# Attention stage: next tile's projection chunks issued one head pair later

## What was changed

Six of the seven chunks are issued one pair later, and the seventh, `qT_tr`, after phase 2 of the last pair, just ahead of the multiplication by Wproj. No chunk is issued ahead of pair 0. The chunks themselves and all else are the same.

```diff
-            sched = {0: [0], 1: [1], 2: [3], 3: [4], 4: [5], 5: [2], 6: [6]}                 if INTERLEAVE else {}
+            sched = {1: [0], 2: [1], 3: [3], 4: [4], 5: [5], 6: [2]} if INTERLEAVE else {}
...
                         pair_phase2(prev[0], prev[1])
                     prev = (c, heads)
                 pair_phase2(prev[0], prev[1])
-                if not INTERLEAVE:
+                if INTERLEAVE:
+                    if len(kvq) > 6:
+                        kvq[6]()
+                else:
                     for chunk in kvq:
                         chunk()
```

## The program it belongs to

```python
x = x + _layernorm(_L0_attn_ref(_layernorm(x), Wq, Wkv, Wproj))
x = x + _layernorm(_L0_ffn_ref(_layernorm(x), w1, b1, w2, b2))

def _L0_attn_ref(x, Wq, Wkv, Wproj):         # 16 heads, 4 KV heads, head size 64
    q = x @ Wq.T
    k, v = split(x @ Wkv.T)
    q = q / (norm(q) + EPS); k = k / (norm(k) + EPS)
    q = q * cos + rotate_half(q) * sin; k = k * cos + rotate_half(k) * sin
    mask = (cols <= rows) & (cols > rows - 512)
    attn = softmax(where(mask, q @ k.T / 8, -inf))
    return (attn @ v) @ Wproj.T

def _L0_ffn_ref(x, w1, b1, w2, b2):           # 1024 -> 4096 -> 1024
    return relu(x @ w1 + b1) @ w2 + b2
```

## The kernel as it stood

| | |
|---|---|
| time, median of 2 runs | 4753.25 us |
| the profiled execution | 4753.69 us, span of its slowest core 4752.1 us |
| spans of the 8 cores | 4738.6 to 4752.1 us |
| mean granted TensorE clock of that core | 0.699 |
| busy: PE, DVE, ACT | 2692.7 us (57%), 1748.1 us (37%), 1261.4 us (27%) |
| chain that ended last: PE, DVE, issue, ACT, DMA | 44%, 24%, 12%, 8%, 4% |
| PE in slices 1 to 25 of 40, in tenths | 2445455455544445455455544 and then 6 to 7 |

### Profiler output for the unedited kernel

One profiled execution on the slowest core, in us unless ns is written; L12 is line 12 of the kernel. 1 busy time (PEld: TensorE's weight loads), 2 busy tenths in 40 slices (PEclk: granted clock), 3 DMA queues, 4 the chain that ended last, 5 costly groups with the idle time before them and its releaser, 6 DMA issues.

```text
span 4752.1 us, 50431 instructions; the slowest of 8 cores (4738.6 to 4752.1 us)
## 1 busy us (share of the span) xinstructions
PE 2692.7 (57%) x15808; PEld 1292.4 (27%) x15808; DVE 1748.1 (37%) x4530; ACT 1261.4 (27%) x4001; POOL 9.4 (0%) x21
## 2 busy tenths in 40 slices
PE   2445455455544445455455544777677776667776
PEld 1122233233322123233223332222222222222222
DVE  2333333333333333333333332333433333333333
ACT  1344344344433344344344441000000000000000
POOL 0000000000000000000000000000000000000000
PEclk7665565555555565565665566888888888888888
DMA  7000000000000000000000013000000000000000
GB/s 130 18 10 10 18 10 10 18 10 10 10 18 10 18 10 10 18 10 10 18 10 10 10 32 67 18 18 18 18 27 18 18 18 18 18 18 18 18 18 18
DMA packets 20724, 93.13 MB, mean 20 GB/s; under 512 B 2336, under 2 KB 2352, under 8 KB 19056
## 3 DMA queue, kind: packets, MB, share of 16 engines
q1 hardware_dynamic: 18432, 67.12, 4.1%
q0 software_dynamic: 2032, 22.79, 2.9%
HBM read 78.89 MB, written 33.55 MB: 24 GB/s over the span
## 4 chain that ended last, share of the span: by engine, by line
PE 44%; DVE 24%; issue 12%; ACT 8%; DVEq 6%; DMA 4%; ACTq 2%; SPq 0%; POOL 0%; POOLq 0%
PE psO L711 6%; DVE sb_aT L573 6%; PE ptr L679 5%; DVEq L794 5%; PE psX L711 5%; DVE sb_hT L683 5%; PE pjq L365 4%; PE pjq L631 4%; PE psAV L591 3%; PE ptr L563 3%; DMA sb_xt<-x 3%; PE psE L693 2%; DVE sb_st L253 2%; PE pjq L304 2%; ACT sb_junk L515 2%
## 5 line engine op out<-in xcount | busy, mean ns | idle before, releaser
L563 PE MATMUL ptr<-sb_ident,sb_E 128*128 128x128 bf16 x2240 | 304.3, 289 | 709.1 <-DVE sb_aT L573 698.8
L683 DVE TENSOR_SCALAR sb_hT<-ptr,sb_b1f 128x128 bf16<-128x128 bf16 x1024 | 290.7, 284 | 522.7 <-PE ptr L679 521.9
L679 PE MATMUL ptr<-sb_ident,sb_hT 128*128 128x128 bf16 x1024 | 232.4, 227 | 410.8 <-DVE sb_hT L683 243.5
L276 PE MATMUL ptr<-sb_ident,sb_ln 128*128 128x128 bf16 x512 | 64.8, 307 | 637.2 <-DVE sb_ln L270 592.3
L563 PEld LDWEIGHTS ptr<-sb_ident,sb_E 128*128 128x128 bf16 x2240 | 187.5, 124 | 808.2 <-issue 801.7
L591 PE MATMUL psAV<-sb_aT,sb_VR 128*64 128x128 bf16 x2240 | 330.9, 306 | 82.5 <-DVE sb_aT L573 82.5
L573 DVE COPY sb_aT<-ptr 128x640 bf16<-128x640 bf16 (+4 forms) x720 | 263.4, 366 | 243.0 <-PE ptr L563 218.5
L679 PEld LDWEIGHTS ptr<-sb_ident,sb_hT 128*128 128x128 bf16 x1024 | 100.9, 99 | 752.5 <-issue 752.5
L693 PE MATMUL pjq<-sb_warena,sb_lt 128*128 128x512 bf16 x1024 | 297.4, 393 | 1.3 <-DVE sb_lt L282 1.3
L711 PE MATMUL psO<-sb_warena,sb_hT 128*128 128x512 bf16 x1024 | 283.0, 445 | 0.0
L262 ACT ACTIVATE sb_st<-sb_st,sb_epsc 128x1 f32<-128x1 f32 x128 | 37.7, 294 | 911.6 <-DVE sb_st L258 911.6
(11 more groups left out here) (124 smaller groups left out, 4387.1 us busy)
## 6 DMA issues: line engine op xcount, KB each, us to landing
sb_xt<-x SPq DMA_DIRECT2D x32, 512.0 KB, 4.1
sb_warena<-w POOLq DMA_DIRECT2D x8, 2048.0 KB, 47.3
x1s<-sb_x1t SPq DMA_DIRECT2D x32, 512.0 KB, 2.8
sb_x1t<-x1s SPq DMA_DIRECT2D x32, 512.0 KB, 3.9
y<-sb_xt SPq DMA_DIRECT2D x32, 512.0 KB, 2.9
sb_warena<-wq POOLq DMA_DIRECT2D x1, 2048.0 KB, 26.1
sb_warena<-wp POOLq DMA_DIRECT2D x1, 2048.0 KB, 38.9
sb_warena<-wkv POOLq DMA_DIRECT2D x1, 1024.0 KB, 14.2
```

The source lines that it names most:

```text
L563: E("pe", lambda e, eb=eb, jj=jj, slot=slot: e.transpose(ptr[:, slot * 128:(slot + 1) * 128], eb[:, jj * 128:(jj + 1) * 128], ident[:]), r ...
L679: E("pe", lambda e, m=m, slot=slot: e.transpose(ptr[:, slot * 128:(slot + 1) * 128], hTb[:, m * 128:(m + 1) * 128], ident[:]), reads=(f"{h ...
L683: E("dve", lambda e, m=m, slot=slot: e.tensor_scalar(hTb[:, m * 128:(m + 1) * 128], ptr[:, slot * 128:(slot + 1) * 128], b1f[:, m:m + 1], ...
```

## Forecast, written ahead of the run

No engine is full; a chain hopping between PE, ACT and DVE, and PE's order, bound the attention stage. 113 us (23 full tiles) plus 28 us (eight early) gave 141, 4753 - 141 = 4612; predicted 4610 us, range 4555 to 4670.

## On the chip

The kernel now needs 4.3% less time.

The changed kernel takes 4545.6 us (median of 11 runs) against 4753.6 us (10 runs of the kernel before): ratio 0.9574, 95% interval 0.9553 to 0.9594. That is 208 us less. 4610 us was predicted, with a range of 4555 to 4670 us.

The account below looks back on a forecast made before the run.

Parts of the forecast that it names:

- The main cause: Start of a tile: copy wait and KV matmuls, 4.75 us, leave the way to pair 0's scores; matmuls fill PE's idle 3.62 us.
- The price of that move: Pair 0: 0.6 us a tile lost, scores on the lower clock and KV matmuls perhaps ending a little after ACT.
- The transposes of q: From pair 6 to PE's 0.92 us wait for `sb_yT` before Wproj: about 0.9 us gained, 0.1 lost a tile.
- The other chunks cost in their new pairs what they cost in the old ones: Chunks one pair later: no net change, as neighbouring pairs are alike; the K chain leaves pair 1, delays pair 2 equally.
- the 4.9 us a tile: Attention stage, full-window tile: net 4.1 us from the KV matmuls' move plus 0.9 less 0.1 us from q's transposes.
- The early tiles: Eight early tiles of the two sequences: shorter Exp passes hide less, say 3.5 us gained each, 28 us in all.
- the sum of 141 us: Whole kernel: 113 us from 23 full-window tiles plus 28 us from eight early ones; feed-forward stage unchanged.
- What was named as likeliest to keep the gain under 2%: K chain 2.5 us dearer, PE's clock falling: 1.5 us a tile remains, 4705 us; chance 0.12 for within 2%.

## Afterwards

### Why the prediction was right in kind and too small in size

**The main cause.** The eight matmuls that project the next tile to its keys and values (the KV matmuls), with a 1.19 us wait for their input ahead of them, stood in TensorE's order before the scores of the first head pair, which need none of them. Issued after those scores they run while TensorE would idle 3.62 us for ScalarE's Exp passes. With this one move the kernel took 4608.4 us against 4758.2 us (ratio 0.9689, 0.9672 to 0.9706), 150 us of the 208 us that the whole change brought. It was predicted as such and for this reason. The clock is not what makes this gain: with six chunks moved by one pair and the transposes of q kept among the pairs, the kernel took 4610.2 us against 4758.2 us, 148 us less, at the same mean granted clock of 0.59 over the attention stage.

**The price of that move: too high.** The prediction took 0.6 us a tile off the 4.75 us, for scores on the lower clock and KV matmuls that outlast ScalarE. The way from the first transpose to the softmax sum of pair 0 fell by 4.61 us (8.54 to 3.93), and with the KV matmuls alone moved, the next interval was unchanged (7.00 and 7.01 us). So the price was 0.1 us: in one tile of the changed kernel the KV matmuls end at 1314.91 us and ScalarE's read of the scores in `psE` at 1314.97 us. They also ran faster in their new place, 3.0 us for the eight on average where they had taken 3.5 us.

**The transposes of q: nearly right.** 0.8 us net was predicted for moving them out of the pairs to just ahead of the multiplication by Wproj: 0.9 us gained and 0.1 us lost. A pair with them takes 7.29 us (pair 6 before), one with no chunk 6.36 us (pair 7 of the changed kernel), so 0.93 us was gained. The loss did not come, as the next paragraph says.

**"The other chunks cost in their new pairs what they cost in the old ones": the step that failed.** The intervals here run from the softmax sum of one head pair to that of the next, as means over 22 tiles of the slowest core.

- The K transposes cost the same: 6.77 and 6.75 us with them in a pair. The q chain became 0.24 us dearer (10.13 to 10.37 us).
- Against a pair with no chunk, 6.35 us, the first half of q cost 3.06 us and now costs 2.30 us.
- The interval with the second half of q went from 9.23 to 8.99 us. In the mean of all eight cores it fell by only 0.06 us (8.97 to 8.91).
- The K chain became 0.35 us cheaper: pair 1 is 1.73 us shorter without it, pair 2 is 1.38 us longer with it than a pair with no chunk.
- A term was missing altogether: the Wproj matmuls, which were not moved, have their result copied out 0.42 us sooner after the last copy to `yT`, their input (6.52 to 6.10 us), with eight transposes put ahead of them.

These come to 0.76 + 0.24 + 0.35 + 0.42 - 0.24 = 1.5 us a tile, and with the 0.5 us and 0.1 us above they are most of the 2.3 us by which the 4.9 us a tile fell short of 7.2 us. Over 23 tiles the 1.5 us are 35 us, half of what the forecast lacked.

**The larger part of that is TensorE's clock: the first half of q and the Wproj matmuls.** The mean granted clock over the attention stage is 0.59 before and 0.63 after. The prediction counted the clock only as a loss. Two stretches of the same work show what it does. Here is the first q half of one tile of the kernel before and of the changed kernel (stretch, busy of PE, PE's weight loads, DVE, ACT and POOL, granted clock, DMA share, GB/s):

```profile
1436.00:1439.60 3.60, 3.60 (x11) 1.05 (x10) 0.58 (x2) 0.00 (x0) 0.00 (x0) 0.50 0.00 0
```

```profile
1329.40:1332.30 2.90, 2.57 (x17) 1.07 (x18) 0.58 (x2) 0.08 (x2) 0.00 (x0) 0.71 0.03 8
```

At 0.50 of full speed, the lower of the two levels (1.2 GHz), nearly the whole stretch is the eight matmuls. At a mean of 0.71 the clock rose to 2.4 GHz on the way, and the same eight (one of them has no record in this trace) fit into 2.9 us with the first scores behind them.

Six cores have a full record of both kernels. There a group of matmuls gets shorter where its own granted clock rose, and longer where it fell (means over 22 tiles, range over the six cores):

| group | before: us, clock | changed: us, clock |
|---|---|---|
| first half of q, 8 matmuls | 3.27 to 3.46, 0.53 to 0.57 | 2.68 to 2.80, 0.68 to 0.70 |
| second half of q, 8 | 2.85 to 3.20, 0.59 to 0.68 | 3.27 to 3.37, 0.55 to 0.57 |
| Wproj, 16 | 5.60 to 5.90, 0.61 to 0.65 | 5.13 to 5.20, 0.69 to 0.70 |

The same holds from tile to tile inside one kernel: in the kernel before, on its slowest core, the 16 Wproj matmuls take 4.90 us in the tile with the highest granted clock, 0.73, and 6.56 us in the one with the lowest, 0.54. So the clock accounts for 0.66 us (3.40 to 2.74 us in the mean of the six cores) of the 0.76 us at the first half of q, and for 0.6 us (5.78 to 5.17 us) at the Wproj matmuls, which more than pays for the transposes ahead of them. It doesn't account for the 0.24 us at the second half, whose matmuls ran slower than before.

Work in a pause of TensorE is one thing that brings the higher clock: with nothing moved, eight transposes of the identity in the 0.92 us pause before the Wproj matmuls cut the mean of these from 535 to 483 ns and the kernel by 0.75% (ratio 0.9925, 0.9905 to 0.9944). The Trainium skill, "TensorE: Matmul & The Clock Gate", section "Part 1: The HAM clock gate", says that the throttled state is the default and that activity releases it; the trace agrees as to activity, with a granted clock of 0.61 to 0.65 over the Wproj matmuls before and 0.72 to 0.74 with this filler. A wait on TensorE can therefore cost more than its length.

Why the clock rises sooner at the first half of q in its new pair is not shown: no run moved that chunk alone. The interval with it took 8.65 us in the changed kernel and 9.09 us when only the transposes of q, some 50 us earlier, were put back among the pairs, so the clock there depends on more than its own pair. The 0.35 us of the K chain was not isolated either, and its cause stays open. With the KV matmuls and the transposes of q moved and all other chunks left in place the kernel took 4569.0 us (ratio 0.9612), so what the shift of those other chunks brings is about 0.4% in all.

**The early tiles: undersized.** 3.5 us each was assumed for the eight tiles at the start of the two sequences, whose attention window is not yet full and whose Exp passes are shorter, as they hide less. They gained 5.5 us: the part from the first transpose to pair 0's sum is the same 4.6 us as elsewhere, and only 0.68 us of it comes back in the next interval (6.28 to 6.96 us) when the KV matmuls alone are moved. That is 16 us of the 69 us by which the sum of 141 us fell short of 210 us.

**What was named as likeliest to keep the gain under 2%** was a K chain 2.5 us dearer in its new place and a falling clock. Both went the other way, by 0.35 us and from 0.59 to 0.63.

### What to carry to other kernels

Look, for each engine that runs in order, for the place where it waits on a chain that can't be shortened, and issue there the independent work that now stands ahead of the head of that chain; where that work is no longer than the wait, nearly all of it can be gained (here 4.6 of 4.75 us a tile). When a change fills or opens pauses of TensorE, count the clock as well, in both directions: read the granted clock of the stage and expect matmuls elsewhere in the loop to change their length, some of them for the worse. Cut the loop at events of engines that were not touched and compare interval by interval, since a chunk that moves shows up as a loss in one interval and a gain in another.

### What the runs showed that was not expected

- Work that nobody needs made the kernel faster: 256 extra transposes (8 in each of 32 tiles, 1.03 us a tile), put where TensorE waits ahead of the Wproj matmuls, 34 us less.
- The clock couples places far apart. With only the transposes of q moved back into a pair, the time from the last copy to `yT` to the copy of the Wproj result became 7.23 us, longer than the 6.52 us of the kernel before, which has the same pause there; the mean of one Wproj matmul was 567 ns against 535 ns.
- The second half of q, with the same eight matmuls, ran slower in the changed kernel (about 3.3 us where it had taken 3.0), at a granted clock of 0.55 to 0.57 against 0.59 to 0.68, while the first half and the Wproj matmuls ran faster.
- Where a trace lacks matmul records (458 of the 512 of the q halves in the changed kernel), a pause of "issue" (0.3 us) appears ahead of the group, and sums of busy time mislead. Starts on VectorE and ScalarE don't, and the traces of six of the eight cores lack no record.
